# Weight loads in two lots, earlier transposes of the last keys, and the MLP's first layer begun on half of the rows

### Which function is being tuned?

```python
# x: (1, 4096, 256), H = 16 heads of 16, r = 32, HID = 1024
def attn(x):
    proj = quant4(x) @ ternary_weight(Wqkv_w).T + Wqkv_b      # one projection for q, k and v
    q = proj.reshape(B, N, h, dk).transpose(0, 2, 1, 3)
    k = v = proj.reshape(B, h, N, dk)                          # reshaped without a transpose
    q, k = rotary(q, N), rotary(k, N)
    att = einsum('bhnr,bhmr->bhnm', q @ U, k @ U) / sqrt(dk)
    y = softmax(att) @ v
    return quant4(y.transpose(0, 2, 1, 3).reshape(B, N, d)) @ ternary_weight(Wo_w).T

def ffn(x):                                                    # tlin(x, w, s) = x @ w.T * s
    h = silu(tlin(x, w1, s1)) * tlin(x, w2, s2)                # 256 -> 1024
    h = gelu(tlin(h, h1, ...)); h = gelu(tlin(h, h2, ...))     # 1024 -> 1024, exact gelu
    return tlin(h, w3, s3)                                     # 1024 -> 256

x = layernorm(x + attn(x)); x = layernorm(x + ffn(x))
```

### What was edited?

The five pieces of the first lot are issued in two parts: three (pieces 0 and 1 of `w12`, piece 3 of `h1`) before the values of group 7 are stored, when the keys (6, 0) have come in, and the other two where all five stood. `KT_` of the last group moves from units 102 and 106 to 100 and 105, an `FO` step from 100 to 102. In the tail TensorE transposes tiles 0 and 1, computes output blocks 0, 1 and 2 of the first layer on their 256 rows, with the transposes of tiles 2 and 3 between blocks 1 and 2, then computes the other 256 rows of these three blocks and blocks 3 to 7 on all 512 rows. ScalarE's and VectorE's orders follow: tiles 0 and 1 to their end before most of the work on tiles 2 and 3.

```diff
-            100: (FO, 0, 5), 102: (KT_, 0, 7), 106: (KT_, 1, 7), 116: (FO, 0, 6)}
+            100: (KT_, 0, 7), 102: (FO, 0, 5), 105: (KT_, 1, 7), 116: (FO, 0, 6)}
...
         def load_first_layers(pool):
+            pool.wait_ge(x_used, TURN[G - 1] + 1)
+            pool.wait_ge(setup_full, USE[QG, 1, OWN] + 1)
+            pool.wait_ge(k_in[(G - 2) % 2][0], 64 * ((G - 2) // 2))
+            load_pieces(pool, 0, (0, 1), first_lot_in)
+            load_pieces(pool, 1, (3,), first_lot_in)
             store_values(pool, G - 1)
-            pool.wait_ge(x_used, TURN[G - 1] + 1)
             pool.wait_ge(setup_full, USE[PR, 1, G - 1] + 1)
             pool.wait_ge(k_in[(G - 2) % 2][1], 64 * ((G - 2) // 2 + 1))
-            load_pieces(pool, 0, FIRST_LOT[0], first_lot_in)
-            load_pieces(pool, 1, FIRST_LOT[1], first_lot_in)
+            load_pieces(pool, 1, (0, 1), first_lot_in)
...
-            for i in range(TQ):
-                pe.wait_ge(t["x1_ready"], i + 1)
-                for c in range(DC):
-                    ins = pe.transpose(x1T_bank(i)[:, c, :], x1[:, i, c * P:(c + 1) * P], ident[:, :])
-                ins.then_inc(t["x1T_ready"], 1)
+            def turn_x1(tiles):
+                for i in tiles:
+                    pe.wait_ge(t["x1_ready"], i + 1)
+                    for c in range(DC):
+                        ins = pe.transpose(x1T_bank(i)[:, c, :], x1[:, i, c * P:(c + 1) * P], ident[:, :])
+                    ins.then_inc(t["x1T_ready"], 1)
+            def gates(o, rows):
+                for w in range(2):
+                    for c in range(DC):
+                        for r in range(NP):
+                            ins = pe.matmul(PS[:, 2 * (o % 4) + w, rows], w12[:, w, c, o * P:(o + 1) * P], x1T[:, r, c, rows],
+                                            start=c + r == 0, stop=c == DC - 1 and r == NP - 1)
+                return ins
+            first, second = slice(0, QW // 2), slice(QW // 2, QW)
+            turn_x1((0, 1))
             keep_warm(pe, PS[:, 0, :], turned, 4)
             weights_there(pe, t, 0)
+            pe.wait_ge(t["x1T_split"], 2)
+            gates(0, first)
+            gates(1, first)
+            turn_x1((2, 3))
+            gates(2, first)
+            pe.wait_ge(t["x1T_split"], TQ)
             for o in range(HC):
                 if o >= 4:
                     pe.wait_ge(t["gate_read"], o - 3)
-                for w in range(2):
-                    for c in range(DC):
-                        if o + w + c == 0:
-                            pe.wait_ge(t["x1T_split"], TQ)
-                        for r in range(NP):
-                            ins = pe.matmul(PS[:, 2 * (o % 4) + w, :], w12[:, w, c, o * P:(o + 1) * P], x1T[:, r, c, :],
-                                            start=c + r == 0, stop=c == DC - 1 and r == NP - 1)
-                ins.then_inc(t["l1_ready"], 1)
+                gates(o, second if o < 3 else slice(0, QW)).then_inc(t["l1_ready"], 1)
...
                 deviation(0)
                 deviation(1)
+                high(0)
+                high(1)
                 deviation(2)
                 deviation(3)
-                high(0)
-                high(1)
                 high(2)
                 high(3)
...
             scaled(0)
             scaled(1)
             added(0)
+            added(1)
             scaled(2)
-            added(1)
             moments(0)
-            scaled(3)
-            added(2)
             moments(1)
             variance(0)
+            variance(1)
+            scaled(3)
+            inverses(0)
+            normal(0)
+            normal(1)
+            added(2)
             added(3)
+            low(0)
+            low(1)
             moments(2)
-            variance(1)
             moments(3)
             variance(2)
-            inverses(0)
             variance(3)
-            normal(0)
-            normal(1)
             inverses(2)
             normal(2)
             normal(3)
-            low(0)
-            low(1)
             low(2)
             low(3)
```

### What did one profiled run look like?

One profiled execution on the slowest core, in us unless ns is written; L12 is line 12 of the kernel. 1 busy time (PEld: TensorE's weight loads), 2 busy tenths in 40 slices (PEclk: granted clock), 3 DMA queues, 4 the chain that ended last, 5 costly groups with the idle time before them and its releaser, 6 DMA issues.

```text
span 390.2 us, 6148 instructions; the slowest of 8 cores (384.9 to 390.2 us)
## 1 busy us (share of the span) xinstructions
PE 354.8 (91%) x2264; PEld 160.3 (41%) x2264; DVE 234.4 (60%) x534; ACT 279.5 (72%) x331; POOL 23.4 (6%) x48
## 2 busy tenths in 40 slices
PE   2679988999999999999899999699958999999993
PEld 1344332223332322333223333123214888888883
DVE  4687388655696554574493281138739776756445
ACT  2539789899999999999899999759964442212130
POOL 2001000101000001000000030030050000000000
PEclk9988999999999999999999999969997999999998
DMA  6602936849559878355927569669049200000001
GB/s 179 176 24 94 182 104 149 206 136 203 131 118 166 197 154 185 122 122 125 155 72 134 106 120 276 134 160 331 8 116 363 74 3 0 0 2 0 2 4 57
DMA packets 35406, 47.72 MB, mean 122 GB/s; under 512 B 10079, under 2 KB 25774, under 8 KB 35370
## 3 DMA queue, kind: packets, MB, share of 16 engines
q1 hardware_dynamic: 29610, 27.92, 35.4%
q0 software_dynamic: 5088, 18.75, 15.7%
q10 hardware_dynamic: 672, 0.59, 0.5%
HBM read 30.91 MB, written 14.45 MB: 116 GB/s over the span
## 4 chain that ended last, share of the span: by engine, by line
PE 72%; DVE 11%; DMA 7%; ACT 4%; issue 4%; SPq 0%; ACTq 0%; DVEq 0%
PE PS L744 27%; PE PS L736 19%; PE PS L973 15%; PE PS L956 4%; ACT PB L788 3%; DMA KSD<-khl 2%; PE PS L518 2%; DMA qTb<-qb 2%; PE PS L509 2%; DMA KSL<-KSD 2%; DMA xo<-in_xo 1%; PE PS L565 1%; DVE TP L390 1%; ACT xq L1470 1%; PE PS L982 1%
## 5 line engine op out<-in xcount | busy, mean ns | idle before, releaser
L788 ACT ACTIVATE PB<-PS 128x1024 f32<-128x1024 f32 x256 | 238.6, 1067 | 14.6 <-PE PS L736 13.9
L744 PE MATMUL PS<-PB,values 128*17 128x512 f32 x1024 | 136.5, 605 | 0.9 <-ACT PB L788 0.9
L736 PE MATMUL PS<-QSL,KSL 49*128 49x512 f32 x512 | 100.3, 462 | 8.6 <-DMA KSL<-KSD 4.5
L736 PEld LDWEIGHTS PS<-QSL,KSL 49*128 49x128 f32 x512 | 42.5, 188 | 124.8 <-ACT PB L788 114.7
L1034 ACT ACTIVATE hf_r<-PS,s 128x512 f32<-128x512 f32 x16 | 10.8, 690 | 45.8 <-PE PS L973 45.8
L744 PEld LDWEIGHTS PS<-PB,values 128*17 128x17 f32 x1024 | 17.1, 95 | 39.2 <-issue 36.2
L973 PE MATMUL PS<-hidden_b_r,h_r 128*128 128x512 f32 x128 | 29.3, 390 | 0.0
L973 PE MATMUL PS<-hidden_a_r,h_r 128*128 128x512 f32 x128 | 29.2, 389 | 0.0
L617 DVE CAST khl<-PS 128x512 fp32r<-128x512 f32 x15 | 10.4, 691 | 31.0 <-PE PS L518 25.7
L608 DVE SCALAR_TENSOR_TENSOR xq<-PS,mx,alpha 128x256 f32<-128x256 f32 x32 | 13.9, 479 | 21.7 <-PE PS L509 21.5
L973 PEld LDWEIGHTS PS<-hidden_a_r,h_r 128*128 128x128 f32 x128 | 24.0, 188 | 5.0
(11 more groups left out here) (163 smaller groups left out, 302.6 us busy)
## 6 DMA issues: line engine op xcount, KB each, us to landing
h_r<-in_mlp POOLq DMA_DIRECT2D x16, 512.0 KB, 11.2
KSD<-khl SPq DMA_DIRECT2D x30, 256.0 KB
KSL<-KSD SPq DMA_DIRECT2D x30, 256.0 KB, 5.4
VSD<-values POOLq DMA_DIRECT2D x8, 544.0 KB, 4.3
KSL<-KSD SPq DMA_DIRECT2D x30, 128.0 KB, 5.8
w_r<-in_mlp POOLq DMA_DIRECT2D x6, 512.0 KB, 7.2
xg<-in_x POOLq DMA_DIRECT2D x5, 512.0 KB, 6.6
xg<-in_x SPq DMA_DIRECT2D x3, 512.0 KB, 4.2
```

The costliest lines, as they stand in the source:

```text
L736: ins = pe.matmul(PS[:, 2 * slot + e, :], KSL[r, key_slot, kt % 16 * P:(kt % 16 + 1) * P], QSL[r, g, :], start=True, stop=True, tile_posit ...
L744: ins = pe.matmul(ACC[i * 32:i * 32 + VW, :], V17[:, TQ * g + 2 * e + odd, unit, :], probs[odd][:, e * QW:(e + 1) * QW], start=unit == 0, ...
L788: act.activation(PB[:, pair % RING, :], PS[:, slot:slot + 2, :].rearrange("p a b -> p (a b)"), ACT.Exp).then_inc(probs_ready, 1)
```

### How long did it take before?

| what | value |
|---|---|
| median time, 3 executions | 392.44 us (391.89 to 411.9) |
| profiled execution: its time, its span on the slowest core (5) | 392.5 us, 390.2 us |
| spans of the cores | 384.9 to 390.2 us |
| busy on core 5: TensorE, ScalarE, VectorE | 91%, 72%, 60% |
| share of the chain that ended last: TensorE, VectorE, DMA, ScalarE | 72%, 11%, 7%, 4% |
| ScalarE's exponentials, 256 of 128x1024 | 238.6 us, 1067 ns of one |

### What was predicted before the run?

ScalarE's exponentials were taken to set attention's pace until the last group's first keys are missing; in the tail VectorE's statistics delay the first layer. 392.44 - 5.5 (attention) - 0.7 (tail) = 386.2 us, between 384.0 and 390.5.

### What happened to the run time?

Run time went down by 1.0%.

The changed kernel takes 389.12 us (median) against 393.17 us for the kernel before, timed beside it on the same chip: ratio 0.9896, 95% interval 0.9868 to 0.9924, about 4.1 us less. In a few executions of either kernel the cores of one die run at a lower granted clock (411.9 us and more, 422.57 us in one of the nine here), and ratios and means leave these out. The execution profiled took 387.31 us, with spans of 381.7 to 384.8 us (384.9 to 390.2 us before).

What follows compares the result with a forecast made beforehand.

Steps and rivals of the forecast that it cites:

- main term: Attention, last group's first keys: 5.5 of the slowest core's 6.15 us of ScalarE idle time won by earlier weights and key transposes.
- small term for the tail: First layer in halves: 24 halves run while VectorE works, TensorE ends near 316.5 us instead of 317.25, 0.7 us won.
- The store was to meet 1 MB instead of 2.5 MB: Last group's first keys: with three of five weight pieces issued some 15 us earlier, their store meets only 1 MB.
- forecast landing of the store: Last group's first keys: store lands near 241 us instead of 246.7, reload near 248, ahead of the need at about 249.6.
- Transposing the last keys two units sooner: Attention's last group: late keys turned about 3.8 us sooner, counted within the 5.5 us won, with no separate size.
- VectorE's last split: Tail: comes about 1.8 us later in the new order, so TensorE starts the second halves near 304.3 us.
- forecast end of the first layer: Tail: TensorE ends the first layer near 316.5 us instead of 317.25.
- The rival: Early 1.5 MB near 215 us delays last tokens' projection or previous keys' reload: some 5 us stall, 396 us; no own chance given.

### Why was the prediction right in direction and short in size?

Forecast were 6.2 us less, 386.2 us; measured were 4.1 us less, 389.12 us, within the range of 384.0 to 390.5 us. Of the 2.9 us between the two times, 0.7 are the starting point: the kernel before took 392.44 us when the forecast was made and 393.17 us beside the changed one. The mechanism of the main term held, its size was too large, and the small term for the tail failed.

**The main cause, as forecast: weights out of the way of the last keys' round trip.** In the kernel before, 2.5 MB of MLP weights were issued just ahead of the store of the last group's first keys. That store's 0.52 MB then shared the DMA engines with 1.90 MB of GpSimd's loads, its reload was issued 9.7 us behind it, and ScalarE, which sets attention's pace, sat idle for 6.15 us on the slowest core. With the lot divided and nothing else changed, so that 1.5 MB went out some 15 us earlier, the reload followed the store by 5.4 to 7.2 us (8.2 to 9.8 before) and the kernel took 388.62 us, ratio 0.9893, as large a gain as that of the whole change. Holding the whole lot back until the store had landed moved the contention to the reload and made the kernel slower, 397.9 us. So the gain comes from 1.5 MB leaving the whole stretch of store and reload.

**The size of this term was taken from one core of one profile.** The forecast counted 5.5 of the 6.15 us that ScalarE sat idle on the slowest core. On that core attention (from the store of the second-last group's values to the first copy of the last accumulator) did become 6.5 us shorter, but over the eight cores it became 4.48 us shorter (86.43 to 81.95 us), 2.0 us on core 4. Two things make the time follow less than the slowest core's gap. The slowest core of an execution is chosen by other delays too: in the changed kernel it was core 3, which reached the store of those values at 202.05 us when the cores' mean was 199.81 us, before anything of the change acts, and with the gap gone that delay is what the maximum shows. And the gap is not gone in every execution: two runs with the same attention code and another tail took 82.39 and 82.69 us in the mean, with gaps left on two cores in the first (one of them took 84.90 us) and on four in the second. Over 17 executions of the kernel before and 8 of the changed one, the mean span of the cores fell by 3.7 us (387.3 to 383.6) and the span of the slowest by 4.3 us (390.6 to 386.3), while between the two profiled executions the slowest fell by 5.4 us.

**The store was to meet 1 MB instead of 2.5 MB: it met none in front, and the 1 MB came behind it.** The earlier 1.5 MB delayed the reload for which the second part waits, so this part was issued 0.1 to 2.5 us behind the store. On five cores the reload then followed the store by 6.1 to 6.4 us, on the three where the 1 MB came within 0.9 us of the store by 8.9 to 10.3 us, as long as in the kernel before (8.2 to 9.8 us). The forecast landing of the store near 241 us came at 238.9 us on core 5 and at 245.2 us on core 3. Those three cores show no gap either: the store also went out 3.9 us sooner, so their reload was still issued 41.8 to 43.2 us behind the values' store, against 45.1 to 46.6 us before.

**Transposing the last keys two units sooner: forecast as a part of the gain, alone worth nothing.** Alone it gave ratio 1.0021. The store was issued 3.9 us sooner into the same backlog, and its reload only 0.1 us sooner in the mean over the cores (12.7 instead of 9.7 us behind the store on core 5). With the lot divided as well it does bring the reload forward on half of the cores: in three profiles with both parts the reload was issued 39.0 to 39.5 us behind the values' store on 12 cores and 41.8 to 43.9 us on the other 12, with the lot divided alone 42.2 to 44.8 us. Attention's mean was 83.33 us with the lot divided alone, with gaps left on three cores, and 81.95, 82.39 and 82.69 us in three profiles with both. The times do not tell the kernels apart (ratios 0.9893 alone, 0.9896, 0.9892 and 0.988 with both), so the size of this share stays open.

**The first layer in halves: forecast 0.7 us won, measured no gain.** With this part alone the kernel took 392.77 us, ratio 0.9999 (0.9969 to 1.0029). The last layer started at 86.41 to 86.93 us behind the accumulator's copy in three kernels with the new order, against 86.59 us before. The price of the halves was near: 0.134 us for one against 0.125 us from the last layer's rows, 0.4 us more for the 48 of them. Two steps failed. First, the forecast followed VectorE's statistics and left out ten warming matmuls which stand in TensorE's queue ahead of the transposes of the first two of the four row tiles. Before, those operands came later and the matmuls cost nothing. Now they do: on core 4 of the changed kernel, where the granted clock was 0.50 for most of them, the ten took 3.85 us and the first layer started 12.94 us behind the accumulator's copy; on core 2 they took 2.76 us and it started at 11.76 us. The Trainium skill, TensorE: Matmul & The Clock Gate, section Step-by-step: what each phase is for, says that matmuls stay in program order and only weight loads are pulled ahead; the trace agrees, as the transposes came at 11.22 us on core 4 though the first tile was normalised by 9.9 us. From its start to its end the layer took 15.85 us on every core, so it ended as late as it started. VectorE's last split, for which the second halves wait and which was to come 1.8 us later, came 2.5 us later (16.20 instead of 13.66 us in the mean), and the forecast end of the first layer, 27.9 us behind the copy, became 28.49 us. Second, the sum stopped at the end of the first layer. No output block is complete before the second halves, so VectorE's first gate comes at 18.23 instead of 16.64 us, its eight blocks of 1.85 us end later, and the second layer waits 0.5 us for them. From the first layer's end to the last layer's start it takes 58.44 instead of 58.02 us. With the new tail alone the first layer ended 0.6 us sooner, and 0.42 us of it went there.

**The rival came true in a small part.** The forecast feared that the early 1.5 MB would delay the keys before the last ones. Their reload was issued 25.1 to 27.9 us behind the store of the second-last group's values instead of 21.7 to 21.8 us, but it had slack: the profile of the changed kernel shows no gap in attention. With the lot divided alone, two cores show gaps of 0.42 and 0.84 us there, and with both attention parts and the old tail one core shows 0.65 us; the stall of some 5 us did not come. The projection of the last tokens was not delayed: on core 5 it ran at 220.03 us, 220.61 us before.

### What carries over to other kernels?

A store that is reloaded on the critical path is one round trip: look at what other queues issue ahead of and during both halves, and move the bulk to a stretch where no waited-for transfer is in flight. Issuing the store sooner into the same backlog, or putting the backlog behind the store, did not help. On several cores, do not take a gap's worth from the slowest core of one profile: look at all the cores and at what makes the next one slow. When work on an engine is started sooner, check what stands in its queue ahead of it and who must consume its first complete result.

### What did the runs show of the hardware that was not expected?

- A store of 0.52 MB in SyncE's queue took 12.7 us to the reload behind it when 2.60 MB of GpSimd's queue passed beside it, and 5.4 us when no load was issued ahead (the same on eight cores). In the first case none of its packets moved in the first 5.1 us.
- Loads issued just behind such a store slow it as well. Over three kernels with the same attention code, the 1 MB was issued 0.1 to 0.9 us behind the store on 12 cores, and the reload followed the store by 8.9 to 11.0 us; on the other 12 cores it was issued 1.0 to 3.0 us behind, and the reload followed by 6.1 to 6.6 us. The store is two transfers issued 0.8 us apart; that the second of them is the one that waits is not shown by a run.
- In the tail the granted clock falls to 0.50 and comes back at different moments on the cores of one execution: ten equal warming matmuls took 2.76 to 3.85 us in the changed kernel. With four instead of fourteen of them, all cores had 1.0 to 1.1 us without work just ahead of the first layer; four kept 1.0 into it and four fell back to 0.50, where sixteen matmuls took 3.3 to 3.65 us instead of 2.15. The four that fell had come back to 1.0 at 7.9 to 8.7 us behind the accumulator's copy, the four that kept it at 9.2 to 10.8 us; whether that decides between them no run shows.
